# Fillers moved ahead of the first scores, one product moved from VectorE to ScalarE, and small reorderings

## The edit

Seven fillers come between the first layer's queries and its first scores. The fillers around `rows1(0)` go from 5 + 2 + 2 to 6 ahead of it and none behind. `rms(h)` goes from VectorE to ScalarE, behind `rows_in(h)` for the first half and between two exponentials for the second. `masked(n)` gains a wait on the transpose that read its ring slot last. Several copies, reciprocals and transposes change places in the lists.

```diff
@@ block.scalar
+            def rms(h):
+                act.wait_ge(p_rstd, h + 1)
+                act.wait_ge(v_hat, h + 1)
+                nc.scalar.activation(x1[:, h, :], x1[:, h, :], ACT.Identity,
+                                     scale=small[:, h, 4:5]).then_inc(a_x1, 1)
@@ fast() of ScalarE
                 exp_tile(10)
+                rms(1)
                 exp_tile(11)
...
                 exp_tile(13)
+                probs_hi(9)
                 queries_hi(1, 1, 0)
                 queries_hi(1, 1, 1)
-                probs_hi(9)
@@ ScalarE, first layer
             exp0(0, 0)
+            context_hi(0)
             exp0(0, 1)
             context_in(1, 0)
-            context_hi(0)
             exp0(0, 2)
+            values_hi(0)
             weights0()
-            values_hi(0)
...
             rows_in(0)
+            rms(0)
             exp0(1, 0)
@@ block.vector
-            def rms(h):
-                dve.wait_ge(p_rstd, h + 1)
-                dve.wait_ge(v_hat, h + 1)
-                v.tensor_scalar(x1[:, h, :], x1[:, h, :], small[:, h, 4:5], None, ALU.mult).then_inc(v_x1, 1)
...
                 dve.wait_ge(pe_s, n + 1)
+                if n >= RING:
+                    dve.wait_ge(pe_pT, n - RING + 1)
@@ VectorE, first layer
             maximum0(0)
+            probs0_in(0, 2)
             sums0(0)
             contexts0_join(0)
-            probs0_in(0, 2)
...
             hat(0)
-            rms(0)
             rows_in(0)
@@ fast() of TensorE
                 probs_T(8)
+                probs_T(9)
                 absorb(1, 1)
-                probs_T(9)
@@ TensorE, first layer
             queries0()
+            filler(7)
             scores0(0, 0)
...
             contexts0(0, 0)
+            probs0_T(0, 2)
             contexts0(0, 1)
-            probs0_T(0, 2)
...
             scores0(1, 1)
-            filler(5)
+            filler(6)
             rows1(0)
-            filler(2)
             scores0(1, 2)
-            filler(2)
             queries1(0, 0, 0)
```

More of the change, by code:

```diff
@@ L190, in xattn_kernel @@
             sem(n) for n in ("v_t1", "v_fused", "v_g", "a_ssq", "v_bns", "v_bn")]
-        p_w, p_r2, p_rstd, v_hat, v_x1 = [sem(n) for n in ("p_w", "p_r2", "p_rstd", "v_hat", "v_x1")]
+        p_w, p_r2, p_rstd, v_hat, a_x1 = [sem(n) for n in ("p_w", "p_r2", "p_rstd", "v_hat", "a_x1")]
         pe_hatT, v_lnT, a_lnT, pe_q, a_qT, pe_a, a_q, v_q = [
@@ L823, in residual @@
                 dve.wait_ge(a_gate, 1)
-                dve.wait_ge(v_x1, h + 1)
+                dve.wait_ge(a_x1, h + 1)
                 dve.wait_ge(pe_att, h + 1)
@@ L877, in general_path @@
                 rows_in(1)
-                rms(1)
                 general_attention(0)
@@ L939, in fast @@
                 reciprocal(9)
+                normalise(9)
                 probs_lo(4)
-                normalise(9)
+                reciprocal(10)
                 masked(12)
-                reciprocal(10)
                 normalise(10)
@@ L949, in fast @@
                 reciprocal(12)
+                probs_lo(6)
                 queries_lo(1, 0, 1)
                 masked(13)
-                probs_lo(6)
                 probs_lo(7)
@@ L959, in fast @@
                 probs_lo(9)
+                queries_lo(1, 1, 1)
                 masked(14)
@@ L962, in fast @@
                 probs_lo(10)
-                queries_lo(1, 1, 1)
                 probs_lo(11)
@@ L966, in fast @@
                 normalise(14)
+                reciprocal(15)
                 masked(16)
-                reciprocal(15)
                 masked(17)
```

## What the kernel has to compute

```python
def L0(x, ctx):                       # x 32x56x256, ctx 32x1500x128
    proj = ctx @ W_mem.T
    attn = softmax(x @ proj.T / sqrt(256))
    c = attn @ proj
    gate = sigmoid(concat(x, c) @ W_gate.T + b_gate)
    fused = x + gate * c
    return fused * rsqrt(mean(fused ** 2) + 1e-6) * norm_w
def L1(x, ctx, mask):                 # 16 heads of 64
    q = layernorm(x) @ Wq / 8;  k, v = split(ctx @ Wkv)
    x = x + tanh(attn_gate) * (masked_softmax(q @ k.T) @ v) @ Wo
    return x + tanh(ff_gate) * gelu(layernorm(x) @ W1) @ W2
```

## Where the time went without the edit

| what | value |
|---|---|
| time, median of 3 runs | 121.47 us (121.15 to 121.75) |
| profiled execution, its own time | 120.98 us |
| its span on the slowest core (core 6) | 119.2 us |
| spans of the 8 cores | 115.6 to 119.2 us |
| chain that ended last, by engine | PE 87%, DMA 5%, DVE 4% |
| busy share of core 6 | PE 93%, DVE 60%, ACT 51%, POOL 16% |
| granted clock, 9 to 12 us from the start, by core 0 to 7 | 1.00, 0.55, 1.00, 1.00, 1.00, 0.66, 0.50, 1.00 |
| granted clock of core 6, 12 to 15 us | 0.64 |
| warm-up: 7 matmuls of 128x128 on core 6 | 1.52 us |
| fillers on core 6's chain ahead of and behind scores0(1, 2) | 0.45 and 0.64 us |
| TensorE busy from 30 to 60 us | 29.40 us of 30 on core 6, 29.55 on core 4 |

### Its profile

The page is one execution under the profiler, slowest core; times in us unless marked ns, Lnnn a source line. Parts: engine busy times, 40 slices in busy tenths (PEclk is TensorE's granted clock), DMA queues, the critical chain, the costliest instruction groups (busy, mean ns, idle before and its releaser), DMA issues.

```text
span 119.2 us, 2357 instructions; the slowest of 8 cores (115.6 to 119.2 us)
## 1 busy us (share of the span) xinstructions
PE 111.1 (93%) x828; PEld 95.2 (80%) x828; DVE 71.3 (60%) x212; ACT 60.2 (51%) x150; POOL 19.4 (16%) x32
## 2 busy tenths in 40 slices
PE   6739999997999999989999999999999999999990
PEld 6516468745799877969999999899989988999970
DVE  0153577368617888989799799879995341320101
ACT  4002264042378475589598678988873344331200
POOL 3000028108993600050000000000000020010000
PEclk9975699999999999999999999999999999999999
DMA  3899999999670008100081000000000000000011
GB/s 102 194 286 326 288 300 331 334 345 329 208 294 17 5 0 305 47 5 0 0 280 77 0 0 0 3 0 5 0 0 0 3 5 0 0 3 5 3 52 47
DMA packets 3338, 12.52 MB, mean 105 GB/s; under 512 B 373, under 2 KB 762, under 8 KB 2938
## 3 DMA queue, kind: packets, MB, share of 16 engines
q1 hardware_dynamic: 3322, 12.32, 32.1%
HBM read 12.06 MB, written 0.26 MB: 103 GB/s over the span
## 4 chain that ended last, share of the span: by engine, by line
PE 87%; DMA 5%; DVE 4%; issue 1%; SPq 1%; DVEq 0%
PE ps L1237 8%; PE ps L1196 6%; PE ps L1276 6%; PE ps L1292 6%; PE ps L1301 6%; DMA ctxT<-in_ctxt 5%; PE ps L1150 5%; PE ps L1122 5%; PE ps L1224 5%; PE ps L1252 4%; PE ps L1253 4%; PE ps L1254 4%; PE ps L1226 4%; PE ps L1225 4%; PE ps L1210 3%; PE ps L1268 3%
## 5 line engine op out<-in xcount | busy, mean ns | idle before, releaser
L466 ACT ACTIVATE ctxT<-ctxT,cmin 128x375 f32<-128x375 f32 x28 | 16.9, 603 | 3.9 <-DVE cmin L802 3.7
L802 DVE CUSTOM_DVE_ANT_0 ctxT<-ps,mbias 128x375 f32<-128x375 f32 x28 | 14.9, 546 | 3.7 <-PE ps L1226 3.2
L819 DVE TENSOR_TENSOR pT_lo<-ps,pT_hi 125x384 fp32r<-125x384 f32 x28 | 14.7, 551 | 2.4 <-ACT pT_hi L475 2.0
L475 ACT ACTIVATE pT_hi<-ps 125x384 fp32r<-125x384 f32 x28 | 13.0, 490 | 5.5 <-PE ps L1237 5.4
L1237 PE MATMUL ps<-ident,ctxT 128*125 128x128 f32 x84 | 13.3, 277 | 0.0
L1237 PEld LDWEIGHTS ps<-ident,ctxT 128*125 128x125 f32 x84 | 11.9, 187 | 0.7 <-issue 0.2
L813 DVE TENSOR_SCALAR ctxT<-ctxT,rsum 128x375 f32<-128x375 f32 x28 | 11.6, 414 | 0.6
L1252 PE MATMUL ps<-pT_hi,cn_hi 125*128 125x256 f32 (+1 forms) x36 | 11.7, 324 | 0.0
L1224 PE MATMUL ps<-cT_hi,q_hi 128*128 128x376 f32 x28 | 10.7, 382 | 0.5 <-DVE cmin L802 0.3
L1254 PE MATMUL ps<-pT_hi,cn_lo 125*128 125x256 f32 (+1 forms) x36 | 10.8, 300 | 0.0
L1253 PE MATMUL ps<-pT_lo,cn_hi 125*128 125x256 f32 (+1 forms) x36 | 10.8, 300 | 0.0
(11 more groups left out here) (123 smaller groups left out, 208.4 us busy)
## 6 DMA issues: line engine op xcount, KB each, us to landing
ctxT<-in_ctxt SPq DMA_DIRECT2D x6, 500.0 KB, 10.6
ctx<-in_ctx SPq DMA_DIRECT2D x2, 768.0 KB, 17.9
wq<-in_wq SPq DMA_DIRECT2D x2, 512.0 KB, 15.3
ctxT<-in_w SPq DMA_DIRECT2D x1, 1024.0 KB, 6.2
wo<-in_wo SPq DMA_DIRECT2D x1, 1024.0 KB, 5.0
wq<-in_w SPq DMA_DIRECT2D x1, 1024.0 KB, 5.2
ctx<-in_nat SPq DMA_DIRECT2D x1, 512.0 KB, 11.1
wkT<-in_wkt SPq DMA_DIRECT2D x1, 512.0 KB, 17.0
```

Source lines behind the costliest of these rows:

```text
L466: nc.scalar.activation(v, v, ACT.Exp, bias=cmin[:, n:n + 1], scale=-1.0, accum_out=sums[:, n:n + 1]).then_inc(a_exp, 1)
L802: v.tensor_tensor_reduce(out=sc[:, n % RING, :], in0=ps[:, SB[n % 2], ODD:ODD + CH], in1=mbias[:, b, :], scale=-1.0, scalar=-NEG, op0=ALU. ...
L819: v.tensor_tensor(pT_lo[0:KP, u % 2, :, cols], transposed(n), pT_hi[0:KP, u % 2, :, cols].bitcast(fp32), ALU.subtract).then_inc(v_pT, 1)
```

## Measured

Run time went down by 2.5%.

The changed kernel takes 118.32 us, median of 4 runs (118.18 to 118.37), against 121.31 us (121.11 to 121.75) for the kernel before on the same chip: ratio 0.9747, 95% interval 0.9716 to 0.9778. Its profiled execution took 118.27 us, its slowest core spans 116.5 us. On a second chip the same kernel gave 118.35 us, ratio 0.9774 (0.9755 to 0.9793). Some executions of any kernel come out over 1.5% above its fastest; medians and ranges hold them, ratios leave them out.

A forecast was written before the change was run, and what follows sets the result against it. TensorE was taken to bound the kernel, with 87% of the chain that ended last. The terms summed as 121.5 - 2.2 - 1.2 + 0.4 = 118.5 us, 8 times in 10 between 117.2 and 120.1 us.

The forecast's parts named there:

- The clock: TensorE ahead of the first scores: seven fillers in the idle time keep the granted clock up, 2.2 us off the slowest core.
- What the fillers cost: First layer's first scores: a core whose load lands early may start them up to 0.3 us later.
- The product moved off VectorE and the late fillers gone: Before the second layer's queries: rows come about 1.3 us earlier, fillers leave the path, queries start 1.2 us earlier.
- The other orders: The remaining changes of place in the engines' lists: put at nothing.
- Some 0.4 us lost to ScalarE and VectorE under pressure at 40 to 60 us: At 40 to 60 us: ScalarE and VectorE come under pressure, losing some 0.4 us of the gain.
- the ring wait: The wait that `masked(n)` gains on the transpose that read its ring slot last: put at nothing.
- the way to 122.8 us: Before second layer's queries: TensorE rests longer, clock falls, some 3 us of work doubles; ends near 122.8 us; slower given 0.04.

## Afterwards

### Why the prediction was right, and where its terms were off

The predicted time (118.5 us) and the measured one (118.32 us) agree, and the main cause is the one that was named: TensorE's clock. But the total is nearer than its terms, and that is luck: one step put at nothing cost 1.07 us, and it was made good by a gain from the clock that was 0.7 us larger than forecast and a loss of 0.4 us that never came.

**The clock, forecast as 2.2 us off the slowest core.** Right in mechanism, too small. Without the seven fillers, a core whose first context load lands late leaves TensorE idle and then runs scores at half speed; the granted clock on the slowest core was 0.50 from 9 to 12 us, the lower of the two levels, 1.2 GHz. From first scores to the second layer's queries the slowest core then took 23.14 us, against 20.24 us on cores that kept the clock: 2.9 us. The forecast compared whole spans (119.2 with 116.8 us), but the core taken as undisturbed, by a granted clock of 1.00, had itself begun its scores slowly, 1.85 us for four records instead of 1.06. With the fillers alone added to the kernel before, all eight cores took 20.24 us and the profiled execution went from 120.98 to 118.59 us (two chips; in timed runs on one chip, ratio 0.9845, interval 0.9794 to 0.9896). With everything but these fillers, the time was that of the kernel before (ratio 0.998, interval 0.9935 to 1.0025), and three of eight cores ran slow again. Of the 16 cores profiled without the fillers, 7 lost 0.8 to 2.9 us in that part, against the undisturbed cores of the same kernel (six behind an idle stretch of 1.77 to 2.33 us, one that had been slow from its first queries on); of the 48 profiled with them, none lost more than 0.6 us there. The timed runs agree: in each of 43 executions without the fillers some core had a mean clock of 0.986 or less; in 27 with them, the product put back not among them, none had one under 0.994. This is the main cause of the outcome. How much of the 2.5% is the fillers' alone is open between 1.5%, as their kernel gained on its chip, and nearly all, as its profile has it. The Trainium skill, TensorE: Matmul & The Clock Gate, Part 1, says of the gate that "the default state is throttled, and activity releases the throttle"; the trace agrees, with 0.50 after an idle stretch of 2.33 us and 1.00 where fillers stood in it.

**What the fillers cost, forecast as up to 0.3 us on an early core.** On the slowest core they cost nothing: it began its scores at 8.35 us instead of 7.95, but it had waited 1.02 us for its load behind the fillers. The earliest start went from 7.17 to 7.39 us, inside the forecast. But that was too kind in general. Without the fillers and with all else changed, two cores with early loads began at 6.39 and 6.49 us; with the fillers no core of any profile began before 7.15 us. So an early core is held back by some 0.7 us; it is not the slowest, and the time does not show it. The fillers' length had been taken from a warm-up row of 1.52 us in the table; that row holds seven of the warm-up's fourteen records and not seven matmuls, and the figure was near by luck. At full speed they take 1.72 us; at half speed, seen on two cores of one run, 3.14 and 3.02 us, and there the scores began at 10.15 and 9.88 us behind them without waiting for a load.

**The product moved off VectorE and the late fillers gone, forecast as 1.2 us.** The product is the scaling of the rows by their reciprocal root mean square; the queries do not need it, but it stood ahead of their rows on VectorE. Right: 1.30 us. With the three first-layer orders put back that the next step is about, the part from first scores to queries took 18.94 us against 20.24 us before. In the changed kernel, from the transposes of the rows to the queries it is 1.36 us instead of 2.66. The product on VectorE lasts as long as GpSimd's pass beside it (1.86 beside 1.78 us; the second half's, with no pass beside it, took 0.33 us); put back alone, it lengthened the part by 1.3 us and brought the clock down to 0.50 on three cores, so that all of the gain was lost (121.01 us, ratio 1.0007). So the 1.3 us are the product's. The late fillers, forecast as a part of them, brought nothing by going: TensorE waited 1.22 us where they had been.

**"The other orders I put at nothing".** This is the step that failed: they cost 1.07 us. ScalarE now copies the first half's values before it weighs the chunks, and VectorE copies the third chunk of probabilities before its weighted sum. So the sum came 1.03 us later behind the first scores (8.86 instead of 7.83 us), and GpSimd's pass over the values (1.84 us) 0.2 us earlier (8.26 instead of 8.48 us), ahead of it. The sum, 128x3 numbers, went from 0.35 to 1.26 us and ended 0.02 us after the pass, and TensorE then stood waiting for what VectorE does next. With the pass held back and all else as changed, the sum took 0.15 us, 0.73 us came back, and the time fell from 118.35 to 117.82 us; the other 0.34 us were not split. It was the very mechanism that the prediction used for the product 10 us later; it was not looked for where an order changed which of the two starts first. The Trainium skill, SBUF — State Buffer, section "SBUF: two separate sides", states that VectorE and GpSimd share one pair of ports under an exclusive lock, and that a VectorE operation with two SBUF inputs needs it against a GpSimd operation that reads SBUF; the sum has two SBUF inputs, and the trace agrees with its 1.26 us that end with the pass.

**Some 0.4 us lost to ScalarE and VectorE under pressure at 40 to 60 us.** Wrong: nothing on the slowest core. From the queries to the end it took 88.1 us before and 88.1 us after. That also bears out the nothing for the ring wait and the second layer's orders, together.

**The sum again.** On the slowest core: 2.9 us less from the clock, 1.3 us less around the queries, 1.07 us more from the orders, 0.4 us more ahead of the first scores; that makes 2.7 us, the 119.2 us before less the 116.5 us after. The chance that the clock would fall before the queries (the way to 122.8 us) did not come true in the changed kernel, where TensorE's wait there is short; it did where the product was put back.

### What to carry to other kernels

Time a kernel that runs on many cores by what its slowest core does: a core that is late by one load and then loses the clock decides, and here seven matmuls that nobody reads, put into that wait, were worth more than all the reordering. Give them only as much time as the wait has, since at half speed they take nearly twice as long and nothing ends them when the data comes.

When an order changes on one engine, ask which of VectorE's operations now comes behind the start of a pass on GpSimd: here even an operation on three columns ran until the pass ended. Fillers that bridge a wait should stay as long as the wait does; here, with the wait kept and the fillers gone, the clock fell on three of eight cores.

### What the runs showed of the hardware that was not expected

- Idle time alone did not decide whether the clock fell. Without fillers, six stretches of 1.77 to 2.33 us ahead of the first scores ended in slow matmuls, there or one group of scores later, and one of 1.80 us did not; behind the fillers, two of 1.86 and 2.03 us did not. Ahead of the second layer's queries, with the product put back, waits of 1.22 to 1.24 us ended in slow matmuls on three cores and in fast ones on five. So the fillers may do more than shorten the idle stretch; what else they change is not shown.
- The granted clock of a stretch can miss a slow one. With all of the change but the fillers, core 4 had a mean of 1.000 and its four records of scores took 1.93 us instead of 1.06. The durations of a repeated matmul are the safer sign.
- VectorE's sum of 128x3 numbers took 0.15 to 0.16 us where no pass of GpSimd ran beside it. The 0.35 us of the kernel before look like the collision in small: on core 6 it ended 0.02 us after GpSimd's pass over the keys, as the 1.26 us now end 0.02 us after the pass over the values.
